# Projection of the raw input with weights centred on the chip, one-pass row products in two halves, and images normalised two and two

### Which function is being tuned?

```
x = x + dcn(ln_c(x))             # x: (4, 64, 16, 16); ln_c over the 64 channels
t = tokens(x)
t = t + ffn(ln_t(t))             # 8 experts of 64-256-64, the best two of 8, gelu

def dcn(x, w_off, b_off, w_dcn):   # deformable 3x3 convolution, 9 taps
    om = conv3x3(x, w_off) + b_off          # 27 channels: 18 offsets, 9 masks
    ys, xs = grid + tap + om[offsets]       # 9 x 256 places for each image
    sampled = bilinear(x, ys, xs) * sigmoid(om[masks])
    return einsum('bckhw,ock->bohw', sampled, w_dcn)
```

### What was edited?

The projection no longer takes the normalised pixels. The mean over channels is taken out of the weights: `centre` (identity less 1/64, made by ScalarE) times `w_dcn` gives the centred weights (`cw`), which ScalarE copies to both partition halves (`cwe`). The raw input, loaded a second time with channels on partitions (`xraw`), is multiplied with them (`P`: two products of 288 columns for each half of the tokens), and the eviction (`ev`) multiplies each token by its reciprocal root. The copies `xq` are gone. For the row products the rows of offsets are kept in two float32r parts, a high one and the rest (`omlo`), and each product is one pass over each. The statistics, roots and input loads go in two groups of two images, where before they were image 0 and the other three. The warm-up products are 6 instead of 13. All orders and PSUM homes are new. For images 2 and 3 the tokens come in column order from the host.

```diff
-WARM = 13
-SPLIT = 5
+WARM = 6
+FIRST = 2
+HALF_TAPS = TAPS * O // 2
...
-    "xnT0 conv0 xnT1 PA0 xnT2 xnT3 omT0 conv1 conv2 conv3 R2.1 R2.0 R3.0 omT1 T0.1 T0.0 PB2 PB0 PA1 PA2 T0.3 R3.1 T0.4 T0.2 T0.5 "
-    "T0.7 PB1 M0.0 T0.8 T0.6 T1.0 T1.1 M0.4 M0.1 M0.3 M1.0 M0.2 T1.3 T1.2 T1.6 T1.4 T1.5 T1.7 T1.8 M1.1 M1.4 M1.2 M1.3 M2.0 oT0 "
-    "PA3 oT1 PB3 M2.4 M2.3 M2.1 M2.2 xT1 xT0 M3.0 oT2 gate0 H0.2.0 H0.0.0 H0.1.1 H0.0.1 M3.2 M3.1 M3.3 M3.4 H0.1.0 H0.2.1 oT3 "
+    "cw0 P0.0 P1.0 P0.1 xnT0 P2.1 conv0 xnT2 xnT1 xnT3 omT0 conv2 conv3 conv1 P2.0 P3.1 R3.1 R2.1 omT1 R2.0 T0.1 T0.0 R3.0 T0.2 "
+    "T0.3 T0.4 T0.5 M0.0 P1.1 M0.1 T0.7 T0.6 T0.8 M0.2 M0.4 M0.3 T1.1 T1.0 T1.3 T1.2 M1.0 oT0 T1.4 T1.5 T1.8 T1.7 T1.6 M1.4 M1.2 "
+    "M1.3 M1.1 M2.0 xT0 oT1 M2.2 M2.1 M2.3 M2.4 xT1 P3.0 gate0 H0.0.1 H0.0.0 H0.2.1 H0.1.0 H0.1.1 H0.2.0 oT2 M3.0 wdT0 M3.1 M3.2 "
...
-    "stats0 stats1 xn0 xpu0 xn1 xn2 xn3 base0 xq1 pos0 dist0 om2 relu0 haty0 pr0.0.1 pr0.2.1 pr0.0.0 hr2.0 pr0.1.1 hr2.1 pos1 "
-    "hr2.2 pr0.1.0 dist1 pr0.2.0 pr0.3.0 relu1 pr0.3.1 haty1 hr3.0 pr0.4.0 pr0.4.1 pr1.0.1 hr3.1 pr1.0.0 eb1 pr1.1.1 hr3.2 "
+    "stats0 stats1 xn0 xn1 xpu0 xn2 xn3 base0 pos0 dist0 om2 omlo2 relu0 haty0 omlo3 pr0.0.0 pr0.1.1 pr0.0.1 pr0.1.0 pr0.2.1 "
+    "pr0.2.0 hr2.0 pos1 hr2.1 dist1 hr2.2 pr0.4.1 pr0.3.0 pr0.3.1 relu1 pr0.4.0 haty1 hr3.0 hr3.2 pr1.2.1 pr1.0.0 pr1.0.1 "
...
-        big = sb("big", [P, BIG])
-        om_rows = big[:, 0:2 * HW].rearrange("p (i t) -> p i t", i=2)
+        big = sb("big", [P, BIG], F32R)
+        om_hi = big[:, 0:2 * HW].rearrange("p (i t) -> p i t", i=2)
+        om_lo = sb("om_lo", [P, len(SPREAD), HW], F32R)
...
-            sp.dma_start(xt[:, 0:NT, :], x_tok[:, 0:NT, :]).then_inc(ld_xt0, 16)
-            sp.dma_start(xt[:, NT:, :], x_tok[:, NT:, :]).then_inc(ld_xt1, 16)
+            sp.dma_start(xt[:, 0:NT * FIRST, :], x_tok[:, 0:NT * FIRST, :]).then_inc(ld_xt0, 16)
+            sp.dma_start(xt[:, NT * FIRST:, :], x_tok[:, NT * FIRST:, :]).then_inc(ld_xt1, 16)
+            for b in range(2):
+                sp.dma_start(xraw[:, b, :], x_raw[:, b, :]).then_inc(ld_raw[b], 16)
-            sp.dma_start(wproj[:, :], w_dcn).then_inc(ld_wproj, 16)
+            for b in range(2, NB):
+                sp.dma_start(xraw[:, b, :], x_raw[:, b, :]).then_inc(ld_raw[b], 16)
...
-                    first, last = (0, NT) if n[0] == 0 else (NT, NB * NT)
+                    first, last = (0, NT * FIRST) if n[0] == 0 else (NT * FIRST, NB * NT)
...
-            order = "p (s x y) -> p s y x" if b in SPREAD else "p (s y x) -> p s y x"
+            order = "p (s x y) -> p s y x" if numbers(step)[0] in SPREAD else "p (s y x) -> p s y x"
+            return bank(step)[:, 0:HW].rearrange(order, s=ST, x=W)
...
+            act.dma_start(wdcn[:, :], w_dcn).then_inc(ld_wdcn, 16)
             act.wait_ge(pool_const, 3)
+            for half in range(2):
+                last = act.activation(centre[:, half * C:(half + 1) * C], ident[0:C, 0:C], ACT.Copy, bias=-1.0 / C)
+            last.then_inc(centre_ready, 1)
...
-                elif kind == "xq":
-                    act.wait_ge(*saved(xpad_low, f"xpl{b}"))
-                    act.wait_ge(*saved(xpad_high, f"xpu{b}"))
-                    act.activation(token_columns(b), pixels(f"xnT{b}"), ACT.Copy).then_inc(xnt_saved["ACT"], 1)
-                elif kind == "ea":
-                    act.wait_ge(proj_low, upto(f"PA{b}"))
-                    act.activation(proj[:, b, :, 0:SPLIT * O], two_halves(f"PA{b}", SPLIT), ACT.Copy).then_inc(low_saved["ACT"], 1)
-                elif kind == "eb":
-                    act.wait_ge(proj_high, upto(f"PB{b}"))
-                    act.activation(proj[:, b, :, SPLIT * O:], two_halves(f"PB{b}", TAPS - SPLIT), ACT.Copy).then_inc(high_saved["ACT"], 1)
+                elif kind == "cwe":
+                    act.wait_ge(centred, 1)
+                    act.activation(wproj[:, :].rearrange("p (c f) -> p c f", c=2), both_halves("cw0"), ACT.Copy).then_inc(wproj_ready, 1)
+                elif kind == "ev":
+                    act.wait_ge(proj_done, upto("P" + step[2:]))
+                    act.wait_ge(rstd1, 1 if b < FIRST else 2)
+                    act.activation(proj_columns(b, n[1]), both_halves("P" + step[2:]), ACT.Copy,
+                                   scale=rs1[:, NT * b + n[1]:NT * b + n[1] + 1]).then_inc(proj_saved["ACT"], 1)
...
+                elif kind == "omlo":
+                    i = SPREAD.index(b)
+                    dve.wait_ge(*saved(om_saved, f"om{b}"))
+                    dve.scalar_tensor_tensor(om_lo[0:POS_ROW, i, :], bank(f"conv{b}")[0:POS_ROW, 0:HW], boff_col[0:POS_ROW, :],
+                                             om_hi[0:POS_ROW, i, :].bitcast(F32), ALU.add, ALU.subtract).then_inc(om_rest, 1)
...
                     if n[1] == 0:
                         take_bank(step, (rows_abs, upto(f"ay{b}")))
                         for c in range(2):
-                            last = pe.matmul(bank(step)[:, c * HW:(c + 1) * HW], pick[c], om_rows[:, i, :], start=True, stop=True)
+                            pe.matmul(bank(step)[:, c * HW:(c + 1) * HW], pick[c], om_hi[:, i, :], start=True, stop=False)
+                            last = pe.matmul(bank(step)[:, c * HW:(c + 1) * HW], pick[c], om_lo[:, i, :], start=False, stop=True)
                     else:
                         take_bank(step, (mask_done, upto(f"tm{b}")), (last_abs, upto(f"al{b}")), (last_mask, upto(f"tl{b}")))
-                        pe.matmul(bank(step)[:, 0:HW], pick[2], om_rows[:, i, :], start=True, stop=True)
-                        last = pe.matmul(bank(step)[0:3 * W, HW:2 * HW], pick_last, om_rows[:, i, :], start=True, stop=True)
+                        pe.matmul(bank(step)[:, 0:HW], pick[2], om_hi[:, i, :], start=True, stop=False)
+                        pe.matmul(bank(step)[:, 0:HW], pick[2], om_lo[:, i, :], start=False, stop=True)
+                        pe.matmul(bank(step)[0:3 * W, HW:2 * HW], pick_last, om_hi[:, i, :], start=True, stop=False)
+                        last = pe.matmul(bank(step)[0:3 * W, HW:2 * HW], pick_last, om_lo[:, i, :], start=False, stop=True)
                     last.then_inc(rows_done, 1)
-                elif kind in ("PA", "PB"):
-                    low = kind == "PA"
-                    take_two(step, saved(low_saved, f"ea{b}") if low else saved(high_saved, f"eb{b}"))
-                    pe.wait_ge(ld_wproj, 16)
-                    pe.wait_ge(*saved(xnt_saved, f"xq{b}"))
-                    cols = slice(0, SPLIT * O) if low else slice(SPLIT * O, TAPS * O)
-                    for st in range(ST):
-                        rows_ = slice(st * C, (st + 1) * C)
-                        last = pe.matmul(two_banks(step)[:, st * 512:st * 512 + cols.stop - cols.start],
-                                         xnt[rows_, b, st * P:(st + 1) * P], wproj[rows_, cols], start=True, stop=True)
-                    last.then_inc(proj_low if low else proj_high, 1)
+                elif kind == "cw":
+                    take_two(step, (wproj_ready, 1))
+                    pe.wait_ge(ld_wdcn, 16)
+                    pe.wait_ge(centre_ready, 1)
+                    for c in range(2):
+                        last = pe.matmul(two_banks(step)[:, c * 512:c * 512 + HALF_TAPS], centre[:, :], wdcn[:, c * HALF_TAPS:(c + 1) * HALF_TAPS],
+                                         start=True, stop=True)
+                    last.then_inc(centred, 1)
+                elif kind == "P":
+                    z = n[1]
+                    take_two(step, saved(proj_saved, f"ev{b}.{z}"))
+                    pe.wait_ge(ld_raw[b], 16)
+                    pe.wait_ge(wproj_ready, 1)
+                    for c in range(2):
+                        rows_ = slice(c * C, (c + 1) * C)
+                        last = pe.matmul(two_banks(step)[:, c * 512:c * 512 + HALF_TAPS], xraw[rows_, b, z * P:(z + 1) * P],
+                                         wproj[rows_, c * HALF_TAPS:(c + 1) * HALF_TAPS], start=True, stop=True)
+                    last.then_inc(proj_done, 1)
...
-    x_tok = x.reshape(NB, C, NT, P)
+    x_tok = x.reshape(NB, C, NT, P).copy()
+    for b in SPREAD:
+        x_tok[b] = x[b].reshape(C, ST, RPT, W).transpose(0, 1, 3, 2).reshape(C, NT, P)
+    x_raw = x_tok.reshape(NB, C, HW).transpose(1, 0, 2)
+        "x_raw": np.concatenate([x_raw, x_raw]),
-        "w_dcn": np.concatenate([taps, taps]),
+        "w_dcn": taps,
```

More of the change, by code:

```diff
@@ L45 @@
 PE_ORDER = (
[5 rows of a table removed]
[5 rows of a table added]
 ).split()
 ACT_ORDER = (
[5 rows of a table removed]
[5 rows of a table added]
 ).split()
 DVE_ORDER = (
[5 rows of a table removed]
[5 rows of a table added]
 ).split()
 POOL_ORDER = (
-    "rows0 rstd0 rstd1 sel0 dw3 rstdt0 rstdt1 rstdt2 rstdt3 ya0.1 ya0.2 ya0.3 ya1.1 ya1.2 "
+    "rows0 rstd0 rstd1 dw3 sel0 rstdt0 rstdt1 rstdt2 rstdt3 ya0.1 ya0.2 ya0.3 ya1.1 ya1.2 "
 ).split()
@@ L71 @@
     (
```

(90 more changed lines are left out.)

### What does the profiler show before the change?

The page is one execution under the profiler, slowest core; times in us unless marked ns, Lnnn a source line. Parts: engine busy times, 40 slices in busy tenths (PEclk is TensorE's granted clock), DMA queues, the critical chain, the costliest instruction groups (busy, mean ns, idle before and its releaser), DMA issues.

```text
span 87.8 us, 1751 instructions
## 1 busy us (share of the span) xinstructions
PE 81.0 (92%) x558; PEld 47.4 (54%) x558; DVE 64.4 (73%) x193; ACT 48.9 (56%) x93; POOL 21.0 (24%) x39
## 2 busy tenths in 40 slices
PE   3997979999999999999999999999999989999930
PEld 3994644975867678666665555342543323333520
DVE  5966998799997979999999988856792660035540
ACT  4203699869899027605016985740299879784000
POOL 7988700000230200006000700300091230005500
PEclk9999999999999999999999999999999999999999
DMA  1530029522499999999999000000000000000003
GB/s 33 143 131 1 2 41 360 207 64 78 164 271 252 347 299 296 315 287 299 291 291 251 18 0 4 0 0 0 0 7 0 0 0 0 0 0 0 0 0 120
DMA packets 7191, 10.03 MB, mean 114 GB/s; under 512 B 1690, under 2 KB 3520, under 8 KB 7184
## 3 DMA queue, kind: packets, MB, share of 16 engines
q1 hardware_dynamic: 6848, 9.55, 37.2%
q0 software_dynamic: 192, 0.30, 1.0%
q10 hardware_dynamic: 144, 0.10, 0.3%
HBM read 9.08 MB, written 0.85 MB: 113 GB/s over the span
## 4 chain that ended last, share of the span: by engine, by line
PE 82%; DVE 5%; issue 3%; POOL 2%; POOLq 2%; ACT 1%; DVEq 1%; ACTq 0%
PE banks L947 19%; PE banks L998 14%; PE banks L1009 13%; PE banks L931 10%; PE banks L862 6%; PE banks L921 5%; PE banks L889 2%; PE banks L907 2%; PE banks L989 2%; DVE spread_hats L830 2%; POOLq L151 2%; POOL ya L437 1%; DVE onehot L711 1%; PE banks L962 1%; PE banks L980 1%
## 5 line engine op out<-in xcount | busy, mean ns | idle before, releaser
L551 ACT ACTIVATE front<-banks,b_col 128x512 f32<-128x512 f32 x32 | 19.8, 687 | 9.1 <-PE banks L998 9.0
L998 PE MATMUL banks<-x2s,w_sb 64*128 64x512 f32 x64 | 15.4, 609 | 0.0
L830 DVE SCALAR_TENSOR_TENSOR spread_hats<-banks,b_col,spread 128x512 f32<-128x512 f32 (+1 forms) x9 | 6.1, 691 | 12.2 <-ACT spread L540 6.6
L1009 PE MATMUL banks<-front,w_sb 128*64 128x512 f32 (+1 forms) x72 | 15.0, 552 | 0.0
L631 DVE TENSOR_TENSOR front<-hats 128x512 f32<-128x512 f32 (+1 forms) x20 | 11.8, 627 | 1.2 <-PE banks L931 1.1
L523 ACT ACTIVATE front<-banks 128x512 f32<-128x512 f32 x18 | 9.8, 597 | 4.9 <-PE banks L931 4.9
L370 POOL TENSOR_TENSOR rs<-ve,power 128x2 f32<-128x2 f32 (+1 forms) x6 | 5.7, 954 | 24.0 <-DVE ve L680 23.5
L642 DVE TENSOR_TENSOR spread_hats<-spread_hats 128x1024 f32<-128x1024 f32 (+1 forms) x10 | 10.8, 1108 | 0.0
L998 PEld LDWEIGHTS banks<-x2s,w_sb 64*128 64x128 f32 x64 | 6.2, 186 | 6.6 <-issue 3.1
L931 PE MATMUL banks<-ident,front 128*128 128x128 f32 x72 | 8.9, 276 | 0.0
L931 PEld LDWEIGHTS banks<-ident,front 128*128 128x128 f32 x72 | 7.9, 142 | 1.6 <-issue 1.2
(11 more groups left out here) (124 smaller groups left out, 105.0 us busy)
## 6 DMA issues: line engine op xcount, KB each, us to landing
spread_hats<-hat_rows SPq DMA_DIRECT2D x24, 256.0 KB, 5.5
w_sb<-in_w SPq DMA_DIRECT2D x2, 512.0 KB, 3.9
spread_hats<-hat_rows SPq DMA_DIRECT2D x6, 128.0 KB, 6.1
wproj<-in_w_dcn SPq DMA_DIRECT2D x1, 288.0 KB, 3.2
xc<-in_x_ch SPq DMA_DIRECT2D x1, 256.0 KB, 4.5
hat_rows<-hrow SPq DMA_DIRECT2D x2, 128.0 KB
hat_rows<-hrow POOLq DMA_DIRECT2D x2, 128.0 KB, 5.4
xt<-in_x_tok SPq DMA_DIRECT2D x1, 192.0 KB, 2.4
```

Of the source, the lines that this page charges most:

```text
L551: act.activation(hid[:, m % H_RING, half, c, :], two_banks(f"H{h}.{j}.{c}")[:, half * 512:(half + 1) * 512], ACT.Gelu, bias=b1_col[:, col: ...
L830: dve.scalar_tensor_tensor(part(tmp[:, h, j, :]), part(bank(step_o)[:, :]), b2_col[:, j:j + 1], part(spread[:, h, j, :]), ALU.add, ALU.mul ...
L998: last = pe.matmul(two_banks(step)[:, half * 512:(half + 1) * 512], w1_sb[rows_, j, c * P:(c + 1) * P], x2s[rows_, 2 * h:2 * h + 2, :], st ...
L1009: last = pe.matmul(part(bank(step)[O * half:O * half + O, :]), w2_sb[:, j + PAIRS * half, c, :], part(hid[:, (PAIRS * h + j) % H_RING, hal ...
```

### How fast was the old version?

| | before |
|---|---|
| median of three runs | 89.73 us (88.66 to 89.77) |
| time of the profiled execution | 90.05 us |
| its span in the profile | 87.8 us |
| TensorE busy | 81.0 us (92%) |
| VectorE busy | 64.4 us (73%) |
| ScalarE busy | 48.9 us (56%) |
| GpSimd busy | 21.0 us (24%) |
| TensorE in the chain that ended last | 82% |
| granted clock | 1.0 of full speed in every slice |

### Faster or slower?

The kernel now needs 6.8% more time.

| | before | after |
|---|---|---|
| median time | 89.73 us (88.66 to 89.77) | 95.44 us (95.14 to 96.22) |
| ratio of the means | | 1.068, interval 1.058 to 1.078 |
| profiled execution | 90.05 us | 95.53 us |
| its span | 87.8 us | 93.3 us |

The kernel became 5.7 us slower by the medians. Some executions of a kernel come out slower than its others; the ratios in this document are of means without these, and in the experiments without the profiled execution too, and so differ a little from the quotients of the medians.

The account below looks back on a forecast made before the run. TensorE was taken to set the pace from about 15 to 45 us, VectorE close behind. Its queue shortens by about 4.0 us; less 0.6 and 0.9 that leaves 2.5, so 89.73 becomes 87.2 us, between 84.8 and 89.6 us.

Parts of the forecast that it names:

- the sum: Whole kernel: TensorE's queue shorter by about 4.0 us, less 0.6 and 0.9 us, leaves 2.5 us off 89.73 us.
- free room: First 7 us: much of it is only 26 identity products (5.6 us), so three projection steps there leave the crowded stretch.
- 0.6 us for the whole start: Start: loss allowed for normalising two images together and for centring, evicting and using the weights before the first transpose.
- from 45 us on the order is only shuffled: From about 45 us on: the work is the same and only its order changes; no time was counted for it.
- The 1.6 us for the three projection steps moved ahead: Four projection steps, not one, stand ahead of the first convolution, so three leave the crowded stretch, 1.6 us less.
- The 2.4 us for the row products: Row products on TensorE: sixteen one-pass halves take about 1.8 us, 2.8 us less, or 2.4 us where records overlap.
- TensorE as the engine that sets the pace from 15 to 45 us: About 15 to 45 us: TensorE is never idle and sets the pace; VectorE, busy 27.70 of 30 us, stands close behind.
- the 0.9 us for VectorE and the transfers: Loss expected from VectorE's small idle time (2.3 us) and from spreading transfers that images 2 and 3 wait for.
- the 4.6 us in the sum: Row products before the change: their cost on TensorE, taken as 2.0 + 1.3 + 1.3 us.
- an opposite case: Image 3's sampling: VectorE and spreading transfers, not TensorE, set its start, giving 90.3 us; no chance of its own.

### Why was the prediction wrong?

It forecast 87.2 us, 2.5 us faster; the kernel took 95.44 us, 5.7 us slower.

**The main cause of the slowdown is that, in two places where the sum had TensorE at full speed, TensorE idled and its records took up to twice as long: at the start, until about 14 us, and from 42 to 48 us.** With both mended (the selection masks built early, the pauses at the start filled) the time fell from 95.44 to 91.38 us, and with a longer warm-up to 90.75 us: 4.1 to 4.7 of the 5.7 us.

*The start.* The prediction took the identity products at the start for free room, with 7 fewer of them (it read 26 records as 26 products; they are 13) and three projection steps in their place, and allowed 0.6 us for the whole start. This step failed. Those products also came before the moment at which TensorE's records turned short. Before, 13 of them ran without a break until 7.06 us; their records took 421 ns until about 6.5 us and 274 ns from 6.7 us on, and everything that followed was short, even behind a pause of 0.61 us. In the changed kernel six end at 4.4 us, with every record still at 421 ns or more; then TensorE pauses 0.68 us for the weights' transfer and, behind the centring product, 0.83 us for the eviction of the centred weights. Its records stay long until some 14 us: 2.28 us for the centring product, 3.25 us for three projection steps. The profile's granted clock reads 1.00 all through this stretch, so here only the durations tell. With 8 warm-up products and two more in the second pause, and no other edit, the same steps took 1.23 and 1.73 us in the profiled execution, and the first tap transposes started at 18.07 instead of 21.59 us; the median was 92.99 us (91.62 to 95.27). The Trainium skill, "TensorE: Matmul & The Clock Gate", section "Part 1: The HAM clock gate", says that the array is throttled by default and that activity releases it, and that the number of slow products varies between runs of one kernel. The traces agree: in three kernels that begin with the same 13 identity products, the records turned short at about 4.7, 5.5 and 6.5 us. That the same clock is behind the long records of the changed kernel is inferred from their durations.

*The middle.* The prediction said that from 45 us on the order is only shuffled, gave the new orders no price, and did not speak of GpSimd. This step failed too. GpSimd now builds the selection masks (0.55 and 4.14 us) behind the writes of image 3's rows, and those wait for VectorE until 33.7 us. The root for the first tokens, behind the masks, is done at 40.3 us, although its input was ready at 37.2 us. VectorE holds the second image's residual behind it, and TensorE idles for 2.77 us. The granted clock is then 0.50 for about three microseconds (28 sampling records in 4.76 instead of 3.24 us). The masks put back ahead of the writes alone gave 92.39 us, 3.1 us less.

*The 1.6 us for the three projection steps moved ahead.* The prediction counted these steps as gone from the crowded stretch. They went into time that was not free. Before, the first transpose ran at 6.89 us and the first convolution ended at 8.95 us; with short records from 5.1 us on (the pauses filled, profiled execution) it is 8.82 and 11.0 us. The centring product (1.23 us even when its records are short) and the wait for its eviction stood in no term of the sum. A like for like point is the end of the first group of image 2's sampling, where the changed order has one projection step (0.69 us) and one image's output transposes (0.27 us) more behind it. With the pauses filled TensorE is there at 37.6 us, before at 38.9 us: 2.3 us ahead in all, hardly more than the 2.1 us that the row products give. So in that execution the moved steps, with the centring that they need, brought about nothing.

*The 2.4 us for the row products.* This step held, a little over-sized. With them back as plain float32 products the kernel took 92.85 instead of 90.75 us, 2.1 us. The four row steps took 2.1 us with halves and 4.2 us without; in the kernel before they took 4.1 us, and the 4.6 us in the sum had counted twice where records overlap.

*TensorE as the engine that sets the pace from 15 to 45 us, and the 0.9 us for VectorE and the transfers.* That TensorE sets the pace held only up to 26 to 30 us in the changed kernel and its variants. From there the chain that ended last runs over VectorE and GpSimd, in the repaired kernels too, until image 2's sampling (41 to 45 us) or the products behind it (44 to 47 us); with both repairs and 13 warm-up products that is from 26.9 to 44.4 us. In that kernel VectorE's residual keeps TensorE waiting for 1.04 us before image 2's sampling, and its normalising for 0.57 us behind it: 1.6 us, where 0.9 us was allowed, and with no transfer in the chain. The prediction named an opposite case, in which VectorE and the transfers start image 3's sampling late, and priced it at 90.3 us. VectorE's part in it was real, but ahead of image 2's sampling; the rows of image 2 were written 5 us later than before (28.5 for 23.6 us), but no transfer of them stands in the chain, and the price was far too low, since the slow start and the masks stood in neither case.

What stays open: with everything mended the kernel stands at 1.015 times the one before (0.998 to 1.032). By the traces TensorE is then about 1.0 us ahead at the like for like point (38.9 us in both kernels, with 0.96 us more work done), loses 1.6 us in the two waits for VectorE, and reaches the last fold 0.5 us later than before (83.52 for 83.02 us). No run took those waits away. They may come from VectorE's late start: it idles for the first transpose for 3.3 us in that kernel, 5.0 us in the changed one and 1.5 us before. And why some executions of the filled kernels take 3 us more isn't shown.

### What carries over to other kernels?

Identity products ahead of the first real work are not free room: before they are cut or replaced, find out whether what takes their place can run without a pause, and look at durations of equal records, not only at the granted clock. A stall can cost more than its length: here 2.77 us of idle time brought 1.5 us more, at a granted clock of 0.50, while behind waits of 1.04 and 0.57 us it stayed at 1.00. When an order is made anew, follow the slow steps of the idle engines as well: the masks on GpSimd stood at 7 us before, where GpSimd was else idle; behind the writes they took nearly 5 us and finished a root 1.8 us later (40.35 for 38.55 us). And ask after a repair whether the chain is on the same engine as before the change: here it had moved to VectorE for 17 us, while TensorE was still the busiest engine.

### What did the runs show that was not expected?

- The granted clock in the profile reads 1.00 from 0 to 14 us, while equal groups take 1.33 us for four projection records there and 1.24 us for eight at 18.45 us. Behind the idle stretch of 2.77 us it reads 0.50, and there the records are longer as well.
- The centring product starts at 5.05 to 5.21 us in five kernels. It takes 1.23 and 1.89 us in the two with eight unbroken warm-up products ahead of it, and 2.28 to 2.29 us in the three with six and a pause. In the one with 1.89 us its records go from 846 to 403 ns.
- Filling two pauses of 0.68 and 0.83 us with identity products, and starting with 8 of them instead of 6, brought the first convolution forward by 3.5 us in the profiled execution.
- Identity records took 421 ns from the start in every kernel. Where TensorE ran unbroken, records turned short between 4.7 and 6.5 us, at a different time in each of five kernels, though their first eight products are the same.
